# A five-stage software pipeline over 32 image pairs: the loop in its middle is written out

### Which function is being tuned?

```python
h = patches(x) @ W.T + b; h = concat([cls, h]) + pos_embed

xs, z = split(h @ w_in.T)                      # 384 channels each
xs = silu(causal_conv4(xs, w_conv))
delta_raw, b_proj, c_proj = split(xs @ w_xproj.T)
delta = softplus(delta_raw @ w_dt.T + b_dt)
a_mat = -exp(a_log)                            # 384 x 16 states
def step(s, (dt, bt, ct, xt)):
    s = exp(dt[:, :, None] * a_mat) * s + dt[:, :, None] * bt[:, None, :] * xt[:, :, None]
    return s, einsum('bn,bdn->bd', ct, s) + d_param * xt
h = layernorm(h + (scan(step) * silu(z)) @ w_out.T)

qkv = h @ W_qkv.T + b_qkv + top2_routed_lora(h)  # 8 experts, rank 16
h = layernorm(h + softmax(q @ k.T * scale) @ v @ W_proj.T + b_proj)   # 12 heads of 16
```

### What does the change do?

The three pieces of `program` become one: all 36 turns are written out, with constant counts and constant addresses, on all five engines. No operation, tile, buffer or plan is touched, and no wait is added or dropped; `Fori` and the register arithmetic are gone.

```diff
             def it(j, s):
                 part({g: Pair(j, s + d) if j is not None or 0 <= s + d < NPAIR else None for g, d in STAGE.items()})
 
-            for s in range(-2, 4):
-                it(None, s)
-            with engine.Fori(2, (NPAIR - 2) // 2) as j:
-                it(j, 0)
-                it(j, 1)
-            for s in range(NPAIR - 2, NPAIR + 2):
+            for s in range(-2, NPAIR + 2):
                 it(None, s)
```

### What does the profiler show before the change?

How to read it: one execution, slowest core, us unless ns; L and a number is a source line. 1 busy time by engine, 2 the same in 40 slices (tenths; PEclk the granted TensorE clock), 3 DMA queues, 4 the chain that set the end, 5 groups by cost and what they waited for, 6 DMA issues and landing times.

```text
span 3480.7 us, 67539 instructions
## 1 busy us (share of the span) xinstructions
PE 3026.5 (87%) x19904; PEld 1778.7 (51%) x19904; DVE 3149.3 (90%) x4573; ACT 2078.0 (60%) x3729; POOL 1763.4 (51%) x996
## 2 busy tenths in 40 slices
PE   3488999899988998888899898999889899889787
PEld 1155555555554555555555555555555555555455
DVE  2899999999999999999999999999999999999872
ACT  2556556656666655656665665665665666566542
POOL 1545555545555555555555455555555555545530
PEclk8689989999999999998999899999998999999897
DMA  4533444333444433444433344433344443244400
GB/s 125 133 77 93 101 116 116 92 79 92 106 113 120 104 83 83 109 100 118 108 96 90 85 105 113 117 91 89 87 115 99 120 107 90 77 105 99 100 5 8
DMA packets 207119, 336.58 MB, mean 97 GB/s; under 512 B 35836, under 2 KB 185436, under 8 KB 202588
## 3 DMA queue, kind: packets, MB, share of 16 engines
q1 hardware_dynamic: 202928, 329.17, 37.9%
q10 hardware_dynamic: 3756, 2.33, 0.2%
HBM read 268.38 MB, written 62.99 MB: 95 GB/s over the span
## 4 chain that ended last, share of the span: by engine, by line
PE 47%; DVE 29%; issue 16%; ACT 5%; DVEq 1%; ACTq 1%; SPq 1%; POOL 1%; DMA 1%; POOLq 0%
DVE u L862 11%; DVE u L855 7%; DVE mpad L987 5%; PE PS L1147 4%; PE PS L1101 4%; PE PS L1158 4%; PE PS L1150 4%; PE PS L1148 4%; PE PS L1045 4%; PE PS L1089 3%; PE PS L1176 2%; PE PS L1072 2%; PE PS L1079 2%; PE PS L1194 2%; ACT PS L645 2%
## 5 line engine op out<-in xcount | busy, mean ns | idle before, releaser
L559 POOL TENSOR_TENSOR u<-dtxr,Bb 128x788 f32<-128x788 f32 x768 | 1331.0, 1736 | 1347.1 <-DVE u L855 1160.9
L862 DVE TENSOR_TENSOR_SCAN u<-PS,u 128x394 f32<-128x394 f32 x1536 | 1445.8, 962 | 102.1 <-ACT PS L645 70.3
L645 ACT ACTIVATE PS<-dtr,negA 128x392 f32<-128x392 f32 x1536 | 900.4, 590 | 556.8 <-DVE u L862 546.8
L855 DVE TENSOR_TENSOR u<-u,Cb 128x788 f32<-128x788 f32 x768 | 846.9, 1103 | 2.7 <-DMA Cb<-scr 2.6
L1045 PE MATMUL PS<-u,sumR 128*32 128x394 f32 x3072 | 359.9, 542 | 76.9 <-DVE u L855 76.6
L987 DVE TENSOR_REDUCE mpad<-PS 99x4 f32<-99x788 f32 x384 | 363.6, 967 | 52.6 <-PE PS L1158 49.7
L1158 PE MATMUL PS<-kh,q 32*99 32x197 f32 x3072 | 314.4, 367 | 95.9 <-DVE mpad L987 72.3
L774 ACT ACTIVATE region<-PS 99x788 f32<-99x788 f32 x384 | 309.0, 829 | 117.0 <-PE PS L1176 116.6
L1158 PEld LDWEIGHTS PS<-kh,q 32*99 32x99 f32 x3072 | 219.8, 171 | 242.5 <-DVE mpad L987 94.0
L1176 PE MATMUL PS<-q,kh 32*99 32x197 f32 x3072 | 274.6, 354 | 28.1 <-ACT region L774 23.9
L1176 PEld LDWEIGHTS PS<-q,kh 32*99 32x99 f32 x3072 | 190.3, 165 | 128.8 <-ACT region L774 81.3
(11 more groups left out here) (132 smaller groups left out, 4398.8 us busy)
## 6 DMA issues: line engine op xcount, KB each, us to landing
dtr<-dts SPq DMA_DIRECT2D x384, 197.0 KB, 4.7
dtxr<-dxs SPq DMA_DIRECT2D x384, 197.0 KB, 5.1
region<-in_x_dram SPq DMA_DIRECT2D x32, 1176.0 KB, 5.3
Bb<-scr SPq DMA_DIRECT2D x512, 49.2 KB, 4.2
Cb<-scr SPq DMA_DIRECT2D x512, 49.2 KB, 4.0
dts<-dt SPq DMA_DIRECT2D x32, 591.0 KB, 3.1
dxs<-dtx SPq DMA_DIRECT2D x32, 591.0 KB, 3.7
hdump<-hT SPq DMA_DIRECT2D x32, 394.0 KB, 5.1
```

What stands on the lines that cost most here:

```text
L559: TT(u[k % NU][:], dtxr[:, g:g + 2, :], Bb[:, m:m + 1, :].to_broadcast([128, 2, T]), ALU.mult).then_inc(input_term, u_done.step(k))
L645: A(images(PS[:, EB + i, 0:T])[:, :, 1:], images(dtr[:, SR * c + h + i, :])[:, :, 1:], ACT.Exp, scale=negA[:, c, h + i, m:m + 1]).then_inc ...
L855: TT(u[k % NU][:], u[k % NU][:], Cb[:, m:m + 1, :].to_broadcast([128, 2, T]), ALU.mult).then_inc(c_applied, hc_done.step(k))
L862: V.tensor_tensor_scan(u[k % NU][:, i, :], PS[:, EB + i, 0:T], u[k % NU][:, i, :], 0.0, ALU.mult, ALU.add).then_inc(scanned, h_done.step(( ...
```

### What were the times without the change?

| what | value |
|---|---|
| time, median of 3 | 3477.48 us (3468.91 to 3488.44) |
| profiled execution: time, span | 3482.52 us, 3480.7 us |
| mean granted TensorE clock | 0.919 of full speed |
| VectorE busy | 3149.3 us, 90% |
| TensorE busy (matmul) | 3026.5 us, 87% |
| ScalarE busy | 2078.0 us, 60% |
| GpSimd busy | 1763.4 us, 51% |
| instruction queues | 3.03 MB and 2.05 MB, 0.6% of the DMA engines' span |
| chain that ended last, by engine | TensorE 47%, VectorE 29%, issue 16%, ScalarE 5% |

### What was expected?

It took VectorE (busy 90%) and TensorE together to bound the kernel turn by turn, with TensorE's matmuls on the chain at low clock. 26 turns x 0.9 = 23 us less gave 3452 us, between 3415 and 3540.

### Did it help?

Run time went up by 2.2%.

The written-out kernel takes 3556.82 us (median of 4 runs, 3552.06 to 3559.33), the kernel before 3480.97 us (median of 4): a ratio of 1.022, 95% interval 1.0187 to 1.0252. It is slower, by 76 us.

What follows compares the result with a forecast made beforehand.

Steps and rivals of the forecast that it cites:

- the mixture of turns: The 26 middle turns: somewhat more than half fast at 99.7 us, the others 105.7, about 102.4 on average, 23 us less.
- The way to the other side: Without jumps every turn repeats the last, clock falls included: all 26 take 105.8 us, 3543 us in total; slower 0.30.
- That jumps cost time: Turns beginning a loop pass average 105.0 us, those inside 101.7; were all 26 like those inside, 43 us would go.
- code fetched as it runs costs little: Fetching the written-out code should cost little, as the turns already written out show no slowing beside the clock; no size given.
- That written-out code costs nothing else: In the turns already written out, nothing beside TensorE's clock slows them; a turn without a jump takes 99.7 or 105.7 us.

### Why was the prediction wrong?

The forecast was 3452 us, faster, and the kernel took 3556.8 us.

- **The main cause.** Written out with constant counts, most of GpSimd's input terms wait first for VectorE's product, which comes late, on a semaphore instruction, and the multiplication behind it carries the wait for the state sums, which are long done; in the loop the old wait sat on a register instruction ahead and the multiplication itself waited for the product. Where terms follow one another, GpSimd so sits idle 0.98 us for each product in place of 0.91 us, and with that shift the turns fall into a pattern that repeats: 105.82 us each, with TensorE's clock at half speed three times in every turn. With only the order of these two waits turned round, by an edit that raised the count of instructions from 56415 to 56419, and all else written out, the kernel took 3458.5 us, 0.9955 of the kernel before (0.9934 to 0.9976), where the change as made stood at 1.022: 0.0265 of 3480 us, some 92 us, lie in that order.

- **The step that failed: the mixture of turns.** The prediction took it that a turn without a jump takes 99.7 or 105.7 us by the clock alone, and expected somewhat more than half of them to be fast, 102.4 us on average, because nine of the 13 turns inside a loop pass were. Those nine came from code that waits on register values. Of the code that was to run, the trace before held the two turns ahead of the loop, 105.8 us each, and these were the right sample: of the 24 turns from 565.09 to 3101.23 us after, all but one took 105.8 to 106.0 us. Two slips in the sums changed nothing: 3477 less 23 us is 3454 and not 3452 us, and the turn that enters the loop (from 455.57 us, with no jump back in it) stands both among the 13 that begin a pass and as one of the two written-out ones.

- **The way to the other side that was named came near in number (3543 us), not quite in reason.** It said that turns without jumps repeat each other, with the fall of the clock in each at the same place. The turns do repeat, most of them to 0.02 us. But it isn't the missing jumps: with the register counts kept and one jump in place of twelve, the kernel took 3454.7 us, 0.9909 (0.9871 to 0.9947), with turns of 99.7 and 102.5 us between which no jump lay. And it isn't TensorE's own code: with TensorE's program alone as a loop the kernel took 3548.0 us, with the other four engines' as a loop 3460.4 us.

- **That jumps cost time is borne out.** Without eleven of the twelve the kernel is 29 us faster, what the clock makes of it included; the prediction had put up to 43 us on them. The Trainium skill says the same (Runtime: NRT & Kernel Launch, section "Instruction fetch mechanics"): a taken branch to code out of the fetched pages stalls the engine, and kernels prefer to be unrolled for it. The trace agrees in kind: turns that began a pass took 105.0 us on average, those inside one 101.7 us, in part by the clock. It is no forecast of the sum: with every jump gone the kernel took 76 us more, and 0.45% less than before only once the two waits were turned round. That last kernel, with all its turns written out, also bears out that code fetched as it runs costs little.

- **That written-out code costs nothing else was wrong, by 0.07 us at a time.** The prediction compared turn lengths and saw nothing but the clock. GpSimd's idle times, 0.98 us in the written-out turns before the loop and 0.91 us inside it, stood in the same timeline. Taken by itself the difference is worth some 0.6 us in a turn, an estimate: VectorE makes 24 products in a turn, and they took 1.128 us on average in the written-out kernel and 1.103 in the one before. That is under a third of the 2.1 us by which turns grew; the rest went with the lower clock. The Trainium skill names the form to look for (Perfetto Trace Analysis, section "Identifying Dependency Chains"): an instruction that waits for several engines may have the further conditions put on semaphore instructions ahead of it. The built programs bear that out: written out, the late wait sits on such an instruction and the old one on the multiplication. The 0.07 us is what the traces show beside it.

- **What holds the pattern.** That a turn can keep its length with work added was shown: 12 pauses of 2.52 us on VectorE left the turns at 105.8 us and the kernel at 3550.6 us, though VectorE, busy 98.35 of 105.80 us in such a turn, may have had idle time for them. With 26 pauses of 0.94 us, one in each turn, the turns went from 105.8 to 102.4 us in the middle of the run, at a clock of 0.95 in place of 0.89, and the kernel took 3502.9 us, 54 us less than without them. This came at the one turn in mid-run, from 1517.45 us, at which the written-out kernel also had a short turn, of 102.0 us, and then went back. Nor need the shift be an earlier start: in that short turn the input term ahead of the first fall of the clock came 0.28 us later than in the turn before (19.21 us after the turn's start, at 1536.66 us, in place of 18.93, at 1430.56 us), and 28 to 34.5 us after the turn's start the clock was at 1.00 where it had been at 0.50. So more than one shift can move the kernel between patterns; the wait order is the one that the change brought.

- **What stays open.** How the clock decides between patterns wasn't settled: in one run, as GpSimd's program went from constant to register counts, the first fall of the clock lasted three microseconds less in the turn where its terms started earlier, and the pattern dissolved within two turns; why that place decides was not tried. Nor was another small shift on GpSimd tried, which would leave the order of the waits as it is. Constant waits on VectorE, ScalarE and SyncE were not tried by themselves; they were all there in the kernel of 3458.5 us, so they can't hold the slow pattern alone.

### What carries over to other kernels?

When a loop is written out, compare the waits of the built programs too: where a compute instruction has two waits, the old one should be taken ahead, on an instruction of its own, and the late one by the compute instruction itself, as here that order alone was worth some 92 us. Where the trace already holds turns in the form that the change makes everywhere, forecast from these, however few, and not from the more numerous turns of the other form. In a kernel whose turns hold falls of TensorE's clock, read the clock turn by turn: turns of one length to hundredths of a microsecond, next to single turns of another length in the same code (105.80 and 101.99 us here), are a sign that a pattern of the clock has its part in the time, and a small edit then measures the pattern as well as itself.

### What was not expected of the hardware?

Turns settle on a few lengths, and within one stretch of a run they repeat to some 0.02 us: 105.82 us in the written-out kernel, 102.40 us in the second part of the run with a pause in every turn, or a pair of 105.32 and 99.47 us with the two waits turned round. In the written-out kernel the pattern slipped twice, in the turns that began at 1517.45 and 3101.23 us (102.0 us each), and came back in the next turn; the kernel with twelve pauses slipped at the same two turns, and the cause wasn't looked for. The spread of the runs fits: 3552 to 3559 us for the kernel in one pattern, 3457 to 3502 us for the one before over 14 runs.
